# Node update with the experts' rows: the norm moves from VectorE to ScalarE, and the weighing is issued for a later group

## The diff under test

ScalarE makes the norm as rstd * x + moved, with moved = -mean * rstd; VectorE makes the reciprocal and the product and signals them with a new semaphore. VectorE's loop now adds group g and then makes the factors of group g-1. ScalarE has a new function norm, called at tile 2 of a group for the next group. The weighing is called at tile 5 for three groups on, before at tile 0 for two groups on. The square root is called at tile 4 for two groups on, before at tile 3 for one.

```diff
@@ -1046,17 +1046,18 @@
                         link(nc.vector.bn_aggr(mv[:, g % 2, j, :], stats[:, j, :]))
                     dve.sem_inc(var_done, 1)
 
-                add(0)
-                for g in range(GROUPS):
-                    if g < GROUPS - 1:
-                        add(g + 1)
-                    dve.wait_ge(std_done, g + 1)
-                    link(nc.vector.reciprocal(rstd[:, g % 2, :], std[:, g % 2, :]))
-                    if g >= 2:
-                        dve.wait_ge(turned, (g - 1) * GROUP)
-                    for j in range(GROUP):
-                        nc.vector.tensor_scalar(f[g % 2][:, j, :], x[g % B][:, j, :], mv[:, g % 2, j, 0:1], rstd[:, g % 2, j:j + 1],
-                                                ALU.subtract, ALU.mult).then_inc(normed, 1)
+                for g in range(GROUPS + 1):
+                    if g < GROUPS:
+                        add(g)
+                    if g:
+
+                        h = (g - 1) % 2
+                        dve.wait_ge(std_done, g)
+                        if g >= 3:
+                            dve.wait_ge(normed, (g - 2) * GROUP)
+                        link(nc.vector.reciprocal(rstd[:, h, :], std[:, h, :]))
+                        link(nc.vector.scalar_tensor_tensor(moved[:, h, :], mv[:, h, :, 0], -1.0, rstd[:, h, :], ALU.mult, ALU.mult))
+                        dve.sem_inc(rooted, 1)
 
             @block.tensor
             def _(pe):
@@ -1097,19 +1098,31 @@
                         act.wait_ge(multiplied, t - 1)
                     nc.scalar.activation(xt[t % 2][:, :, :], xt_ps[t % 2][:, :, :], ACT.Copy).then_inc(copied, 1)
 
+                def norm(g):
+                    act.wait_ge(rooted, g + 1)
+                    if g >= 2:
+                        act.wait_ge(turned, (g - 1) * GROUP)
+                    for j in range(GROUP):
+                        nc.scalar.activation(f[g % 2][:, j, :], x[g % B][:, j, :], ACT.Identity, bias=moved[:, g % 2, j:j + 1],
+                                             scale=rstd[:, g % 2, j:j + 1]).then_inc(normed, 1)
+
                 weigh(0)
                 root(0)
                 weigh(1)
                 root(1)
+                norm(0)
+                weigh(2)
                 turn(0)
                 for t in range(TILES):
                     g, j = t // GROUP, t % GROUP
+                    if j == 2 and g + 1 < GROUPS:
+                        norm(g + 1)
                     if t < TILES - 1:
                         turn(t + 1)
-                    if j == 0 and g + 2 < GROUPS:
-                        weigh(g + 2)
-                    if j == 3 and 2 <= g + 1 < GROUPS:
-                        root(g + 1)
+                    if j == 4 and g + 2 < GROUPS:
+                        root(g + 2)
+                    if j == 5 and g + 3 < GROUPS:
+                        weigh(g + 3)
                     act.wait_ge(multiplied, t + 1)
                     if j == 0 and g >= 2:
                         act.wait_ge(stored[g % 2], g // 2 * 16)
```

More of the change, by code:

```diff
@@ L979, in update_experts @@
         stats, mv = s.sb("stats", [P, GROUP, 6], F32), s.sb("mv", [P, 2, GROUP, 2], F32)
-        std, rstd = s.sb("std", [P, 2, GROUP], F32), s.sb("rstd", [P, 2, GROUP], F32)
+        std, rstd, moved = (s.sb(n, [P, 2, GROUP], F32) for n in ("std", "rstd", "moved"))
         xt_ps = [s.ps(f"xt_ps{b}", [P, 2, P]) for b in range(2)]
@@ L984, in update_experts @@
         stored = [s.sem(f"stored{b}") for b in range(2)]
-        scaled, cleared, summed, var_done, std_done, normed, chain, turned, copied, multiplied, made = (s.sem(n) for n in (
-            "scaled", "cleared", "summed", "var_done", "std_done", "normed", "chain", "turned", "copied", "multiplied", "made"))
+        scaled, cleared, summed, var_done, std_done, rooted, normed, chain, turned, copied, multiplied, made = (s.sem(n) for n in (
+            "scaled", "cleared", "summed", "var_done", "std_done", "rooted", "normed", "chain", "turned", "copied", "multiplied", "made"))
         with nc.Block() as block:
```

## What the kernel has to compute

```python
# end of _L0_ffn_ref: the rows of the experts, weighed, and cleaned
y_tok = ybuf[idx, pos_g] * (prb * kept)[:, None]
y = jnp.nan_to_num(y_tok, nan=0.0, posinf=10000.0, neginf=-10000.0)
...
x = x + y
# start of _L1_gnn_ref(_layernorm(x, axis=-1), ...)
m = jnp.mean(x, axis=-1, keepdims=True)
v = jnp.var(x, axis=-1, keepdims=True)
f = (x - m) / jnp.sqrt(v + 1e-05)
h = jnp.einsum('nd,df->nf', f, W)
```

## The kernel as it stood

| what | value |
|---|---|
| median of three runs | 10056.8 us (10040.02 to 10068.06) |
| profiled execution | 10044.68 us, span 10042.9 us |
| busy share of the span | PE 61%, DVE 48%, ACT 37%, POOL 50% |
| the update: first load issued, last output copied | 4129.74 us, 4468.72 us |
| in it, VectorE idle for the weighing (L1034 <- ACT y L1092) | 90.8 us |
| in it, ScalarE weighing, 98 instructions of 496 ns | 40.5 us |
| in it, VectorE norms, 98 instructions of 431 ns | 35.4 us |

### One profiled run, no edit

How to read it: one execution, slowest core, us unless ns; L and a number is a source line. 1 busy time by engine, 2 the same in 40 slices (tenths; PEclk the granted TensorE clock), 3 DMA queues, 4 the chain that set the end, 5 groups by cost and what they waited for, 6 DMA issues and landing times. The chain is left out here.

```text
span 10042.9 us, 93881 instructions
## 1 busy us (share of the span) xinstructions
PE 6081.6 (61%) x21950; PEld 4447.8 (44%) x21950; DVE 4837.0 (48%) x8550; ACT 3677.5 (37%) x9689; POOL 5016.6 (50%) x4777
## 2 busy tenths in 40 slices
PE   4445455555729999445555555565557676666735
PEld 3333333333616666333344444444545455555534
DVE  5354455555549894465666666665611111111115
ACT  2455555556312222224555555453212121111212
POOL 3666666666142221326777676674544434444440
PEclk8676667777559999766776777677568777777867
DMA  4333333333331111342333232332611111111118
GB/s 129 93 101 102 100 101 102 93 90 91 110 130 38 46 47 42 101 145 86 89 91 87 82 91 86 88 90 58 170 31 41 36 39 39 38 40 37 41 27 308
DMA packets 559221, 843.30 MB, mean 84 GB/s; under 512 B 120341, under 2 KB 430218, under 8 KB 558378
## 3 DMA queue, kind: packets, MB, share of 16 engines
q0 software_dynamic: 200736, 454.79, 16.7%
q1 hardware_dynamic: 357966, 382.52, 11.8%
HBM read 619.17 MB, written 219.32 MB: 83 GB/s over the span
## 5 line engine op out<-in xcount | busy, mean ns | idle before, releaser
L775 PE MATMUL part<-rows,spread 128*128 x6656 | 2406.3, 519 | 2040.4 <-issue 1020.0
L775 PEld LDWEIGHTS part<-rows,spread 128*128 128x128 f32 x6656 | 1621.0, 260 | 2755.0 <-issue 2486.9
L745 DVE TENSOR_TENSOR agg<-agg,part 128x256 f32 x3328 | 1402.0, 421 | 1968.0 <-issue 689.8
L728 POOL DMA_INDIRECT rows<-h,row x1568 | 1658.6, 1058 | 716.3 <-issue 457.8
L728 POOL DMA_INDIRECT rows<-f,row x1568 | 1554.4, 991 | 762.6 <-issue 452.3
L800 ACT ACTIVATE spread<-iota,place 128x128 f32<-128x128 f32 x3328 | 1016.5, 388 | 2235.4 <-PE part L775 1257.7
L1688 POOL DMA_INDIRECT rows<-gat,src x1122 | 1061.2, 946 | 1297.5 <-DVEq L1896 964.7
L1774 PE MATMUL y_ps<-w,hid 128*128 128x256 f32 x3136 | 879.4, 411 | 671.3 <-issue 667.0
L1912 DVE TENSOR_TENSOR y<-y_ps,b 128x512 f32<-128x512 f32 x196 | 135.6, 692 | 2019.4 <-DMA x<-x 1037.8
L806 ACT ACTIVATE spread<-spread,weight 128x128 f32<-128x128 f32 x3328 | 1017.7, 388 | 14.3 <-ACT spread L802 0.7
L1774 PEld LDWEIGHTS y_ps<-w,hid 128*128 128x128 f32 x3136 | 637.1, 204 | 866.3 <-issue 796.7
(11 more groups left out here) (379 smaller groups left out, 6204.7 us busy)
## 6 DMA issues: line engine op xcount, KB each, us to landing
x<-x SPq DMA_DIRECT2D x56, 896.0 KB, 10.2
expert_rows<-y SPq DMA_DIRECT2D x196, 256.0 KB
made<-expert_rows SPq DMA_DIRECT2D x14, 3584.0 KB
rows<-f,row POOLq DMA_INDIRECT x1568
f<-f SPq DMA_DIRECT2D x28, 896.0 KB
rows<-h,row POOLq DMA_INDIRECT x1568
rows<-gat,src POOLq DMA_INDIRECT x1122
xbuf<-zero SPq DMA_DIRECT2D x128, 128.0 KB
```

Of the source, the lines that this page charges most:

```text
L728: pool.indirect_dma_start(out=rows[:, u, :], out_offset=None, in_=table, in_offset=bass.IndirectOffsetOnAxis(ap=q.row[:, c:c + 1], axis=0) ...
L745: nc.vector.tensor_tensor(sum_t, sum_t, part[:, p % NB, 0:D], ALU.add).then_inc(added, 1)
L775: nc.tensor.matmul(part[:, p % NB, 0:D], spread[:, p % (2 * BANKS), :], row_p, start=True, stop=True).then_inc(multiplied, 1)
```

## On the chip

The edit cost 0.54% of the run time.

The changed kernel takes 10098.57 us (median of 10 runs, 10082.9 to 10124.03) against 10044.34 us (10 runs) for the kernel before: 54 us more, a ratio of 1.0054 with a 95% interval of 1.0041 to 1.0066. The 10056.8 us that stood ahead of the prediction were the median of the first three of these ten runs. The profiled execution took 10099.94 us, its span is 10098.2 us.

A forecast was written before the change was run, and what follows sets the result against it. VectorE sets the pace, and ScalarE's program order makes one serial ring of 27.9 us a group, 5.4 more than now. 11 x 5.4 = 59 us plus 8 at the end, together 67 us, gave 10124 us, range 10092 to 10142.

The forecast's parts named there:

- The mechanism: In the update, the weighing of g+3 stands behind the norm of g+1, so VectorE's wait stays; slower by over 0.3%: 0.90.
- VectorE's share of the ring: VectorE's work left per group of the update, adding, statistics, reciprocal and a product of about 0.2 us: 16.2 us.
- the ring: Per group of the update, VectorE's work, ScalarE's norms, tiles and weighing run serially, with 0.3 us of signals: 27.9 us.
- Seven norms on ScalarE: The norms of one group, moved to ScalarE, were priced like its seven weighings: 2.89 us.
- The tiles between norm and weighing: Three tiles in ScalarE's program, with two multiplications, copies and transposes: 5.6 us, or 3.6 at the faster pace.
- 11 periods: Additions 3 to 13 of the update each pay 5.4 us more: 59 us.
- The end of the update: After the last group's statistics, five more tiles and 5.8 us of norms on ScalarE, with some overlap: 8 us more.
- The sum, 67 us: Growth of the whole kernel from additions 3 to 13 and the end of the update: 67 us, to 10124 us.

## Afterwards

### Why the prediction was right, and where its terms were off

Cause: the change closed a ring between VectorE and ScalarE. The norm of a group waits for factors that VectorE makes only after its next addition; the weighing for VectorE's following addition stands behind that norm in ScalarE's program, with three tiles between. The period of a group rose from 22.5 to 27.4 us over 11 groups. With the weighing called just ahead of the norm, every instruction otherwise kept, the kernel took 67 us less than the kernel before instead of 54 us more, and the period was 16.4 us. The Trainium skill, on the page "PSUM — Partial Sum Buffer", section "Engine vs sequencer instructions", says that the queues of ScalarE, VectorE and GpSimd are strict FIFO; the traces agree: ScalarE idled 13.09 us ahead of a norm (4328.88 to 4341.97) and only then, behind the norm and its tiles, weighed the rows whose seven fetches GpSimd had issued from 4283.57 to 4291.08.

**The mechanism, that the weighing called for three groups ahead would not run ahead: right.** The wait was forecast to stay and the period of a group to grow from 22.5 to 27.9 us, which leaves 11.7 us of waiting beside 16.2 us of VectorE's work. VectorE's wait went from 4.12 to 11.15 us a group and the period to 27.4 us. Moving the weighing alone, with the norms left on VectorE, gained 48 us; moving the norm alone cost 82 us; both together cost 54 us.

**VectorE's share of the ring, 16.2 us: right**, it was 16.28 us with its signal. The product takes 0.17 us, estimated at 0.2.

**Seven norms on ScalarE, priced as seven weighings at 2.89 us: too low.** They take 3.55 us, 3.45 up to the next instruction; one norm is 587 ns, one weighing 499 ns. The norm reads offset and factor for each partition, the weighing only a factor. The Trainium skill, on the page "ScalarE: Activation LUTs", section "What ACT_TABLE_LOAD costs", states about 93 ns more for each operand of this kind; the trace agrees, with 88 ns.

**The tiles between norm and weighing, 5.6 us: too high.** They took 4.67 us. Both products of the ring were priced at the slow clock. The first was slow (2.08 us for its four instructions), the second mostly fast (1.38 us), the third fast (1.03 us). The granted clock by stretch in the changed kernel (us, then busy time of PE, PEld, DVE, ACT and POOL, then PEclk, DMA share, GB/s):

```profile
4345.80:4348.10 2.30, 2.26 (x6) 1.80 (x7) 0.00 (x0) 0.67 (x3) 0.91 (x1) 0.50 0.40 118
4348.10:4349.50 1.40, 1.40 (x8) 1.18 (x7) 0.00 (x0) 0.81 (x3) 0.00 (x0) 0.74 0.06 12
4349.50:4352.00 2.50, 2.40 (x15) 1.85 (x12) 0.00 (x0) 2.46 (x7) 0.00 (x0) 1.00 0.00 0
```

0.50 is 1.2 GHz, 1.00 is 2.4 GHz. TensorE had idled 16.07 us before the first stretch. The ring came to 27.4 us instead of 27.9, and 11 periods cost 53.8 us, not 59.

**The end of the update, 8 us more, from five more tiles and two groups of norms with some overlap: too low.** It cost 13.3 us from the last addition on. The two groups of norms there are 7.1 us, not 5.8, and hardly anything overlaps with them: TensorE stood idle through the first and for 2.87 us of the second. The tiles behind each of them begin at the slow clock again, at 2.07 us for a product (4510.07 and 4523.73).

**The sum, 67 us, was met only in the update, and there by luck.** It grew by 66.7 us, because two errors cancel: the eleven periods cost 5 us less than forecast, the end 5 us more. The whole kernel grew by 54 us. Of the 25 us by which the forecast of 10124 us lies above the measured 10098.57 us, 12.5 us are its base, a median of three runs, and 13 us the smaller growth. In the profiled pair the rest ran 14.4 us shorter behind the update and 3.0 us longer ahead of it, and nearly all of the 14.4 us is in the second aggregation, whose code is unchanged. The line that spreads its indices, in the kernel before and in the one after (duration min/median/max in ns, first and last start):

```profile
L757 DVE TENSOR_TENSOR hot<-iota,fields x205: 1227/1491/1545, 4566.7 to 6888.9; 128x1280 bf16<-128x1280 f32 x102, 128x1024 bf16<-128x1024 f32 x1
```

```profile
L757 DVE TENSOR_TENSOR hot<-iota,fields x205: 1226/1492/1495, 4637.0 to 6945.9; 128x1280 bf16<-128x1280 f32 x102, 128x1024 bf16<-128x1024 f32 x1
```

That is 2322 against 2309 us. The same sign shows in three more kernels with the norm on ScalarE, set against the kernel with only the weighing moved, on one chip: against it, the median times rose by 13 to 20 us less, or fell by as much more, than the lengths of the update in the traces say. Single executions of one kernel scatter by up to 50 us, but with the same sign in all four kernels it is hardly scatter alone. No run isolated it, and its cause stays open.

### What to carry to other kernels

When work moves to an engine that also prepares another engine's next input, look at what stands behind it in that engine's program: a wait for the slow engine, placed ahead of the work that the slow engine needs next, makes one serial ring out of two pipelines. Issue what another engine needs next before anything that waits for that engine; here this was worth about 121 us with the same instructions (67 us less than before instead of 54 us more). Being called for a later group is no lead if the calls in front of it wait: the lead is counted from the last wait that it stands behind.

### What the runs showed of the hardware that was not expected

The same burst of products behind an idle TensorE did not always run the same share of its length at the slow clock. In the changed kernel, after 16.07 us of idling, the granted clock was 0.50 for the first product of a burst, 0.74 over the stretch of the second and 1.00 from the third on (4349.5). With the norm on ScalarE and the weighing at its old place, after 18.25 us of idling, three products of the ring ran below full speed:

```profile
4321.36 2.07 PE L1080 MATMUL out_ps<-w1g,xt 128*128 128x256 f32 x4 [18.25 <-issue]
...
4323.65 1.91 PE L1080 MATMUL out_ps<-w1g,xt 128*128 128x256 f32 x4
...
4325.78 1.38 PE L1080 MATMUL out_ps<-w1g,xt 128*128 128x256 f32 x4
...
4327.22 1.03 PE L1080 MATMUL out_ps<-w1g,xt 128*128 128x256 f32 x4
```

The granted clock there, by stretch:

```profile
4321.00:4323.00 2.00, 1.64 (x4) 1.37 (x5) 0.00 (x0) 0.84 (x4) 0.95 (x1) 0.50 0.33 82
4323.00:4325.00 2.00, 2.00 (x8) 1.53 (x7) 0.00 (x0) 0.96 (x3) 0.00 (x0) 0.50 0.18 53
4325.00:4327.00 2.00, 2.00 (x8) 1.59 (x7) 0.00 (x0) 0.77 (x2) 0.00 (x0) 0.63 0.00 0
4327.00:4329.00 2.00, 2.00 (x13) 1.77 (x12) 0.00 (x0) 1.37 (x5) 0.00 (x0) 1.00 0.00 0
```

The tiles between the end of the norms and the weighing took 7.9 us (4320.94 to 4328.83) where 4.67 + 2 x 1.08 = 6.8 us would have followed from the changed kernel, 1.08 us being a tile at full clock (4517.45 to 4518.53 there). The share also drifted within one kernel: from the start of a norm to the start of the weighing behind it, eleven rounds in a row went from 10.35 up to 11.51 us in this kernel and from 8.48 down to 8.10 us in the changed one. The products say why: the second of the burst went from 1.42 to 1.91 us and the third from 1.03 to 1.53 us in the first, and the second from 1.73 to 1.38 us in the changed kernel. What decides the share stays open. A ring is thus lengthened twice by a tile: by its work, and by the slow clock that was found each time behind the ring's own idle time.
